# Batch schedule of the ternary weights, fillers in the last mLSTM batch, and the start of the FFN stage

**Profile.** One profiled execution on the slowest core, in us unless ns is written; L12 is line 12 of the kernel. 1 busy time (PEld: TensorE's weight loads), 2 busy tenths in 40 slices (PEclk: granted clock), 3 DMA queues, 4 the chain that ended last, 5 costly groups with the idle time before them and its releaser, 6 DMA issues. The chain is left out here.

```text
span 1393.6 us, 23357 instructions
## 1 busy us (share of the span) xinstructions
PE 1234.1 (89%) x7330; PEld 976.1 (70%) x7330; DVE 912.9 (66%) x1842; ACT 779.9 (56%) x1816; POOL 616.1 (44%) x636
## 2 busy tenths in 40 slices
PE   4999999999248999986789999999999999999688
PEld 3788888888024545444668888888888888888566
DVE  6577788883337777754766666676666667665375
ACT  3788777763146777773545555454545555555321
POOL 4224588886335666641323333333333333333143
PEclk9999999995569999997999999999999999999989
DMA  6345344442871111112210101001010101100043
GB/s 207 132 159 167 113 159 150 141 144 85 167 255 45 46 60 53 54 52 91 67 50 13 54 24 53 23 15 54 6 53 23 53 23 34 41 12 5 33 144 117
DMA packets 79423, 110.61 MB, mean 79 GB/s; under 512 B 33792, under 2 KB 37888, under 8 KB 79104
## 3 DMA queue, kind: packets, MB, share of 16 engines
q1 hardware_dynamic: 79360, 109.82, 24.2%
HBM read 75.20 MB, written 28.31 MB: 74 GB/s over the span
## 5 line engine op out<-in xcount | busy, mean ns | idle before, releaser
L1862 ACT ACTIVATE pr<-bank,s_nbias,q_scale 128x256 f32<-128x256 f32 x256 | 141.0, 561 | 207.3 <-DVE s_nbias L1695 207.3
L1791 POOL TENSOR_TENSOR pr<-pr,p_rden 128x512 f32<-128x512 f32 x64 | 99.0, 1547 | 193.4 <-DVE p_rden L1699 193.4
L1787 POOL TENSOR_TENSOR q_scale<-q_me,neg_half 128x4 f32<-128x4 f32 x64 | 64.7, 1010 | 119.6 <-DVE q_me L1678 119.6
L438 DVE SCALAR_TENSOR_TENSOR D<-bank,D 128x384 f32<-128x384 f32 x128 | 69.7, 553 | 72.8 <-PE bank L972 65.8
L1707 DVE TENSOR_TENSOR pT_lo<-bank,pT_hi 128x512 fp32r<-128x512 f32 x128 | 82.2, 683 | 51.2 <-ACT pT_hi L1871 49.4
L1780 POOL TENSOR_TENSOR q_sq<-q_raw 128x512 f32<-128x512 f32 x64 | 68.6, 1072 | 106.6 <-ACT q_raw L1850 106.6
L1923 PE MATMUL bank<-wo_hi,oT_hi 128*128 128x512 f32 x256 | 102.9, 402 | 9.3 <-DVE wo_lo L1644 7.1
L1699 DVE RECIPROCAL p_rden<-p_den 128x4 f32<-128x4 f32 x64 | 11.4, 178 | 152.0 <-ACT pr L1862 152.0
L1923 PE MATMUL bank<-wq_hi,a_xT_hi 128*128 128x512 f32 x256 | 106.9, 417 | 1.7 <-DVE a_xT_lo L1663 1.7
L1923 PE MATMUL bank<-wq_hi,a_xT_lo 128*128 128x512 f32 x256 | 102.1, 399 | 0.0
L1923 PE MATMUL bank<-pool_r,a_xT_hi 128*128 128x512 f32 x256 | 101.7, 397 | 0.0
(11 more groups left out here) (273 smaller groups left out, 3840.5 us busy)
## 6 DMA issues: line engine op xcount, KB each, us to landing
w_stage<-in_L_ffn_w SPq DMA_DIRECT2D x48, 512.0 KB, 3.7
w_int_scratch<-w_stage_int SPq DMA_DIRECT2D x24, 256.0 KB, 2.3
x_res<-in_x SPq DMA_DIRECT2D x8, 512.0 KB, 4.6
ctx_in<-in_ctx SPq DMA_DIRECT2D x8, 512.0 KB, 4.9
kT_scratch<-kT_out SPq DMA_DIRECT2D x8, 512.0 KB, 3.7
v_scratch<-v_out SPq DMA_DIRECT2D x8, 512.0 KB, 4.7
pool<-in_L_xattn_Wq SPq DMA_DIRECT2D x4, 1024.0 KB, 9.7
w_stage<-in_L_xattn_Wo SPq DMA_DIRECT2D x4, 1024.0 KB, 10.3
```

The costliest lines, as they stand in the source:

```text
L438: dve.scalar_tensor_tensor(out=d, in0=psS[i][:, 0:BLK], scalar=DH ** -0.5, in1=d, op0=ALU.mult, op1=ALU.mult).then_inc(s["C_rdy"], 1)
L1787: pool.tensor_tensor(q_scale[:, p, :], q_me[:], core.neg_half[:, 0:GH], ALU.pow).then_inc(s["q_rs"], 1)
L1791: pool.tensor_tensor(pr[:, GH // 2:], pr[:, GH // 2:], rden[:, GH // 2:].unsqueeze(2).to_broadcast([P, GH // 2, S]), ALU.mult).then_inc(s[ ...
L1862: last = act.activation(pr[:, h, :], psS[h // 2][:, (h % 2) * S:(h % 2 + 1) * S], ACT.Exp, bias=nbias[:, h:h + 1], scale=q_scale[:, p, h:h ...
```

**Starting point.**

| what | before |
| --- | --- |
| time, median of 3 | 1393.76 us (1393.09 to 1396.51) |
| time of the profiled execution | 1395.62 us |
| its span | 1393.6 us |
| busy: PE, DVE | 1234.1 us (89%), 912.9 us (66%) |
| busy: ACT, POOL | 779.9 us (56%), 616.1 us (44%) |
| DMA | 110.61 MB, mean 79 GB/s |

**Task.**

```python
# L0 mLSTM (q = layernorm(x), k = v = ctx), 16 heads of 32
C = (q k^T / sqrt(dh)) * D                      # D from the gates, causal
h = (C / (max(|sum C|, exp(-m)) + eps)) @ v
hn = (h - mu) * rsqrt(var + 1e-6) * ln_scale    # per head
x = x + tanh(g_xattn[0]) * hn
# L0 FFN: three weights of 2048 x 512, ternary
def weight_quant(w):
    scale = 1.0 / clip(mean(|w|), 1e-5, None)
    return clip(round(w * scale), -1, 1) / scale
h = silu(bitlinear(x, w1)) * bitlinear(x, w2)
x = x + tanh(g_ffn[0]) * bitlinear(h, w3)
# then L1: cross attention, and a linear layer with weights made of sigmoid planes
```

**Patch.** The sums move to windows 0 and 1, twelve chunks in each, and VectorE takes four of the twelve. The three passes move to windows 2 to 6, five chunks in each, so window 7 has none. Window 7 gets ten groups of four 128x512 matmuls (`filler`) whose result nobody reads, in heads 3 to 5 and 9 to 15. The first slices of W1 and W2 are loaded by two transposing loads in window 7, to the place of the gate weights. The head norm of the last batch leaves `phase1` and stands between the first statistics of `phase2`. In `phase2` the small vectors and the first planes are loaded ahead of the transposing loads.

```diff
-            "wg_hi": sb("wg_hi", [P, 2 * EC, P], F32R), "wg_lo": sb("wg_lo", [P, 2 * EC, P], F32R),
+            "wg_hi": core.wg[:, 0], "wg_lo": core.wg[:, 1],
...
-        SUM_AT = (1, 3, 5, 6, 8, 9, 12, 13)
+        SUMS = ((0, "d"), (1, "a"), (3, "a"), (5, "a"), (6, "a"), (6, "d"), (8, "a"), (9, "a"), (12, "a"), (12, "d"), (13, "a"), (14, "d"))
         ROUND_AT, CLIP_AT, SHIFT_AT = (2, 5, 8, 12, 13), (4, 8, 12, 14, 16), (3, 4, 7, 7, 9)
-        LAST_ROUND, LAST_CLIP, LAST_SHIFT = (2, 4, 6, 8), (4, 6, 8, 10), (3, 4, 5, 6)
-
-        def sum_chunk(b, k):
-            return 8 * b + SUM_AT.index(k) if b < 3 and k in SUM_AT else None
-
-        def pass_chunks(b, k, at, last, per):
+
+        def sum_engine(c):
+            return SUMS[c % 12][1]
+
+        def sums_of(c):
+            return sum(sum_engine(i) == sum_engine(c) for i in range(c + 1))
+
+        def sum_chunks(b, k, engine):
+            return [12 * b + i for i, at in enumerate(SUMS) if at == (k, engine)] if b < 2 else []
+
+        def pass_chunks(b, k, at, per):
 
             found = []
-            if 3 <= b < B - 1:
-                found += [5 * (b - 3) + i for i, at_k in enumerate(at) if at_k == k]
-            if 4 <= b:
-                found += [5 * (b - 4) + i for i, at_k in enumerate(at) if at_k == k + per]
-            if b == B - 1:
-                found += [5 * (B - 4) + i for i, at_k in enumerate(last) if at_k == k]
-            return found
+            if 3 <= b < B:
+                found += [5 * (b - 3) + i for i, at_k in enumerate(at) if at_k == k + per]
+            if 2 <= b < B - 1:
+                found += [5 * (b - 2) + i for i, at_k in enumerate(at) if at_k == k]
+            return [c for c in found if c < NC]
...
-                if b < 3:
-                    for i in range(6):
-                        load_weight(8 * b + 3 + i)
+                if b < 2:
+                    for i in range(8):
+                        load_weight(12 * b + 3 + i)
                     store(b)
-                    for i in range(6, 8):
-                        load_weight(8 * b + 3 + i)
+                    for i in range(8, 12):
+                        load_weight(12 * b + 3 + i)
                 elif b < B - 1:
-                    c = 5 * (b - 3)
+                    for i in range(5):
+                        c = 5 * (b - 2) + i
+                        if c < NC:
+                            store_weight(c)
+                            load_weight(NC + c + 3)
+                        if i == 1:
+                            store(b)
+                else:
+                    sp.wait_ge(s["gates"], B)
                     for i in range(2):
-                        store_weight(c + i)
-                        load_weight(NC + c + i + 3)
-                    store(b)
-                    for i in range(2, 4):
-                        store_weight(c + i)
-                        load_weight(NC + c + i + 3)
-                    store_weight(c + 4)
-                    load_weight(NC + c + 7)
-                else:
-                    for c in range(5 * (b - 3), NC):
-                        store_weight(c)
-                        load_weight(NC + c + 3)
+                        sp.wait_ge(s[f"w_st{i}"], 16 * NC // 2)
+                    for g in range(2):
+                        sp.dma_start_transpose(core.w_first[:, g], core.wq_d[g][0:SL, :]).then_inc(s["w_first"], 16)
                     store(b)
             sp.wait_ge(s["store"], 32 * B)
-            for i in range(2):
-                sp.wait_ge(s[f"w_st{i}"], 16 * NC // 2)
+            sp.wait_ge(s["w_first"], 32)
...
+            def weight_sum(c):
+                dve.wait_ge(s[f"w_ld{c % 3}"], 16 * (c // 3 + 1))
+                dve.tensor_reduce(w_asum[:, c // WQ, c % WQ:c % WQ + 1], w_buf[c % 3], AX.X, ALU.add, apply_absolute_value=True
+                                  ).then_inc(s["w_abs_d"], 1)
+
             def weight_totals():
-                dve.wait_ge(s["w_abs"], NC)
+                dve.wait_ge(s["w_abs_a"], 16)
+                dve.wait_ge(s["w_abs_d"], 8)
                 dve.tensor_reduce(w_tsum[:], w_asum[:], AX.X, ALU.add).then_inc(s["w_tsum"], 1)
...
-                    if b == 2 and k == 14:
+                    for c in sum_chunks(b, k, "d"):
+                        weight_sum(c)
+                    if b == 1 and k == 15:
                         weight_totals()
-                    if b == 2 and k == 15:
+                    if b == 2 and k == 0:
                         weight_scales()
-                    for c in pass_chunks(b, k, CLIP_AT, LAST_CLIP, NH):
+                    for c in pass_chunks(b, k, CLIP_AT, NH):
...
-            p = (B - 1) % 2
-            head_den(B - 1, p)
-            head_var(B - 1)
-            hs = h_raw[:, p, :, :, 0:DH]
-            h4 = h_n[:].rearrange("p (t h) d -> p t h d", t=TPB)
-            hx = h_n[:].rearrange("p (t h) d -> p t (h d)", t=TPB)
-            tail = Chain(dve, s["tail"])
-            dve.wait_ge(s["h_out"], B - 1)
-            tail.link(dve.tensor_tensor(h4, hs, w["ln_g"][:].rearrange("p (h d) -> p h d", h=NH).unsqueeze(1).to_broadcast([P, TPB, NH, DH]),
-                                        ALU.mult))
-            head_root(B - 1)
-            dve.wait_ge(s["h_root"], B)
-            tail.link(dve.tensor_tensor(h_n[:], h_n[:], h_rsi[:].unsqueeze(2).to_broadcast([P, TPB * NH, DH]), ALU.mult))
-            xs = core.x[:, TPB * (B - 1):, :]
-            tail.link(dve.tensor_tensor(xs, xs, hx, ALU.add))
...
-            head_square(B - 1, (B - 1) % 2)
-            head_log(B - 1)
...
+            def filler(b, p, k):
+
+                if k == 3:
+                    pe.wait_ge(s["kv_ev"], 4 * b + 2)
+                for c in range(EC):
+                    pe.matmul(psR[1 - p][:], cT_hi[:, p, c, 0:P], w["wkv_hi"][:, k % 2, c, :], start=(c == 0), stop=(c == EC - 1))
...
+                    if b == 2 and k == 0:
+                        weight_total()
...
+                    if not nxt and (3 <= k < 6 or 9 <= k):
+                        filler(b, p, k)
...
-            for k in range(NSL):
-                for g in range(2):
-                    sp.dma_start_transpose(w1T[:, :, g * FF + k * SL:g * FF + (k + 1) * SL], core.wq_d[g][k * SL:(k + 1) * SL, :]
-                                           ).then_inc(s[f"w_up{k}"], 16)
-            for k in range(NSL):
-                sp.dma_start_transpose(w3T[:, 4 * k:4 * k + 4, :], core.wq_d[2][:, k * SL:(k + 1) * SL]).then_inc(s["w_down"], 16)
...
+            for p in range(2):
+                load_planes(p, p)
+            for k in range(1, NSL):
+                for g in range(2):
+                    sp.dma_start_transpose(w_up(g, k), core.wq_d[g][k * SL:(k + 1) * SL, :]).then_inc(s[f"w_up{k}"], 16)
+            for k in range(NSL):
+                sp.dma_start_transpose(w3T[:, 4 * k:4 * k + 4, :], core.wq_d[2][:, k * SL:(k + 1) * SL]).then_inc(s["w_down"], 16)
...
-            for p in range(2):
-                load_planes(p, p)
...
+            tail = Chain(dve, s["tail"])
+            n_abs_s, n_den, n_inv, h_ss, h_sc, h_vr, h_ve, h_r0, h_rsi, e_norm_eps = (a[:] for a in core.h_small)
+            q = (B - 1) % 2
+            hr = core.h_raw[:, q]
+            hx = core.h_n[:].rearrange("p (t h) d -> p t (h d)", t=TPB)
+
+            def last_spread():
+                h4 = hr.rearrange("p t h d -> p (t h) d")
+                tail.link(dve.tensor_scalar(e_norm_eps, core.e_norm[:, q].rearrange("p t h -> p (t h)"), MLSTM_EPS, None, ALU.add))
+                tail.link(dve.scalar_tensor_tensor(out=n_abs_s, in0=h4[:, :, DH], scalar=-1.0, in1=h4[:, :, DH], op0=ALU.mult, op1=ALU.max))
+                tail.link(dve.scalar_tensor_tensor(out=n_den, in0=n_abs_s, scalar=MLSTM_EPS, in1=e_norm_eps, op0=ALU.add, op1=ALU.max))
+                tail.link(dve.reciprocal(n_inv, n_den))
+                dve.wait_ge(s["tail_sq"], 1)
+                tail.link(dve.tensor_reduce(h_ss, core.sq[:].rearrange("p t n (a d) -> p (t n a) d", d=DH), AX.X, ALU.add))
+                tail.link(dve.tensor_tensor(h_sc, h_ss, n_inv, ALU.mult))
+                tail.link(dve.scalar_tensor_tensor(out=h_vr, in0=h_sc, scalar=1.0 / DH, in1=n_inv, op0=ALU.mult, op1=ALU.mult))
+                dve.tensor_scalar(h_ve[:], h_vr[:], MLSTM_EPS, None, ALU.add).then_inc(s["tail_var"], 1)
+
+            def last_weight():
+                tail.link(dve.tensor_tensor(core.h_n[:].rearrange("p (t h) d -> p t h d", t=TPB), hr[:, :, :, 0:DH],
+                                            core.ln_g[:].rearrange("p (h d) -> p h d", h=NH).unsqueeze(1).to_broadcast([P, TPB, NH, DH]),
+                                            ALU.mult))
+
+            def last_add():
+                dve.wait_ge(s["tail_exp"], 1)
+                tail.link(dve.tensor_tensor(h_sc, h_r0, h_r0, ALU.mult))
```

(78 more changed lines are left out.)

**After the run.** The kernel now needs 2.7% less time.

The kernel after takes 1356.81 us (1355.32 to 1361.28, 4 runs), beside 1395.13 us before (1393.09 to 1398.2): a ratio of 0.9729, 95% interval 0.9698 to 0.9759. The change saves 38.3 us.

A forecast was written before the change was run, and what follows sets the result against it. From the last mLSTM window to the third FFN tile, TensorE at full speed was not the limit; its halved clock, the head norm and load waits were. 9 + 7.5 + 25 - 2.5 - 2 = 37 us saved: 1357 us, range 1346 to 1371.

The forecast's parts named there:

- the 37 us of the sum: Whole kernel: 9 + 7.5 + 25 - 2.5 - 2 = 37 us saved, so 1357 us.
- Clock of the last window: End of last mLSTM window, from about 312 us: with fillers holding the clock, 36 us become 27, saving 9.
- helps GpSimd and removes nothing else: Last mLSTM window: taking the weight passes out helps GpSimd only; no saving of its own was counted.
- Head norm out of the first stage: Boundary before the FFN stage: moved under the first tile's norm, the head norm gives back about 7.5 us.
- First hidden tile turned (transposed) at 31 us in place of 56: FFN stage start: vectors and planes first remove ScalarE's waits; turned after about 31 us, not 56, saving 25 at most.
- The last slices of W1 and W2: FFN stage: eight transposes at 2.4 us each, so W1 and W2 are complete about 22 us after the start.
- 2.5 us given back by the next layer's weights: FFN stage: the other layer's weights, still queued ahead of the third planes, give 2 to 3 us back.
- 2 us for the denser sums of the first two windows: Windows 0 and 1: the denser sums cost about 2 us through VectorE's waits for loads.
- the slower end that the prediction named: Windows 0 and 1: late loads make gaps, TensorE falls to 0.50, gain cancelled, about 1398 us; slower had chance 0.03.

**Why the prediction was right, and where it was not.**

The whole: 1357 us was forecast and 1356.81 us measured. The large terms held in size. The reason given for one of them fell, and two small terms came out otherwise than forecast. That the total agrees to 0.2 us is luck: the saving came out 1.3 us above the 37 us of the sum, and the time before, 1395.13 us, 1.4 us above the 1393.76 us from which it was taken.

The main cause, 17 to 18 of the 38.3 us, is the order of the loads at the start of the FFN stage. ScalarE waited there first for the small vectors (18.5 us) and then for the first planes (8.8 us), which stood in the queue behind twelve transposing loads, the planes behind 6 MB of weights too, and its rounding of the first hidden tile stands behind both waits. With nothing but vectors and planes moved ahead of the transposing loads the kernel before fell from 1395.24 to 1376.84 us. With these loads in their old order the kernel after rose from 1356.81 to 1374.04 us.

**Clock of the last window: 36 us shall become 27, 9 us saved.** The size was right: from the window's fifth head to its end it takes 29.2 us in place of 37.8, which is 8.6 us, and the granted clock is 1.00 throughout, beside a mean of 0.52. The cause was only half right. The prediction said that taking the weight passes out of this window "helps GpSimd and removes nothing else", and that step failed. Without the fillers but with the passes gone, the same stretch took 33.7 us with the clock at 0.50 from the fourth microsecond on, so 4.1 us are there without the fillers and 4.5 us came with them. 2.7 of the 4.1 are time in which TensorE stood idle before. With the fillers but with the passes kept, the stretch took 40.3 us and the kernel 1397.16 us, no gain at all. What I had overlooked stands in the trace of before: ScalarE waits 12.1 us in this window for loads of weight chunks, ahead of the decays that TensorE needs. Fillers placed between the heads can't fill such a gap, because by the code they stand behind the same wait in TensorE's order. In that kernel TensorE was busy for 2.83 of 5.00 us in one stretch, at a clock of 0.50, and the clock came back only some 10 us later.

The parts of this term were off and cancelled. The prediction took 26 to 28 us of busy time, 14 at the full clock, about 10 us of fillers, and gaps to make up 27. The 25.91 us are those behind 320 us; from 309.9 us on it is 35.1. Measured in after are 17.5 us of the window's own work, 11.7 us of fillers and no gap.

**Head norm out of the first stage: 7.5 us.** Right. The boundary went from 9.2 to 1.4 us, which is 7.8. With the head norm put back alone the boundary was 9.2 us again, the kernel took 1365.73 us, 8.9 us more, and the FFN stage was no shorter (32.9 us to the first turn, beside 32.6).

**First hidden tile turned (transposed) at 31 us in place of 56, at most 25 us saved.** Right in size and in what sets it: from the start of the FFN stage it takes 32.6 us in place of 56.1, which is 23.5 us. The last slices of W1 and W2, forecast for 22 us, were waited for until 23.5 us after the start of the stage:

```profile
370.26 1.89 PE L1507 MATMUL bank<-w1T,f_xqT 128*128 128x512 bf16 x4 [1.52 <-DMA w1T<-w_int_scratch]
```

The order gives 17.4 of the 23.5 us (38.7 us to the first turn with the order alone), and the difference of 6.1 fits the two transposing loads that went into the last window, since without them TensorE waits 5.69 us for the first slice of W1; no run moved them alone. The prediction took the vectors' wait of 18.5 us and the planes' wait of 8.8 us away together, and only together do they give this. With the vectors early and the planes late the kernel took 1373.33 us, beside 1374.04 us with both late, since the whole time went over into the wait for the planes (19.04 us). The other half, planes early and vectors late, was not run. By the waits of the kernel with both late it would turn the tile at about 42.8 us (an estimate), 10 us later than in after.

What makes late planes late is the queue more than the transfer. In the kernel with only the planes late their first load was issued 35.2 us after the start of the stage, because the transposing loads held the queue for 23.9 us and the weights of the next layer, 6 MB, for 7.9. Behind these weights the planes' loads then took 9.7 and 10.7 us to land (medians of the two groups of loads), and ScalarE had them 47.5 us after the start. Ahead of the transposing loads, as in after, they took 4.3 and 3.9 us. The Trainium skill, page "DMA: Bandwidth & Descriptors", section "Queues, rings and completion order", says that each DMA engine takes the descriptors of a ring in order. The 10.7 us beside 3.9 agree with that, and they would agree as well with transfers that only share the bandwidth, which no run here tells apart.

**2.5 us given back by the next layer's weights.** Not seen. After is 33.7 us ahead at the first turn and 34.0 us at the end, and ScalarE doesn't wait for the third planes.

**2 us for the denser sums of the first two windows, through VectorE's waits for loads.** The size was near, the way was not seen: in the profile of after VectorE has no wait for a load from 38 to 120 us. In the profiles with the new sums and an ordinary start, the squaring of the head norm of batch 6, in the last window, begins at 310.1, 310.5, 311.5 and 311.6 us, with the old sums at 309.9 to 310.0 us: 0.1 to 1.7 us later. TensorE has a gap of 0.40 us at the border of windows 1 and 2 in all five profiles with the new sums, behind VectorE's work on the weight totals, which now stands there. The row of it, in after without fillers:

```profile
115.72 0.66 PE L879 MATMUL bank<-ident,xln 128*128 128x128 f32 x4 [0.40 <-DVE w_mean L487]
```

In three of the five the clock is near 0.6 in the 4 us behind it, and the two ordinary ones of these are the two late ones (311.5 and 311.6). That is the slower end that the prediction named, a fall of the clock in these windows, in a very small form and not from late loads.

The terms together: 17.4 + 6.1 + 7.8 + 8.6 = 39.9 us, less 0.1 to 1.7, is 38.2 to 39.8, and 38.3 us is measured.

**What to carry to other kernels.**

When two waits for transfers follow one another on an engine, the later landing hides the earlier one: moving one load alone may gain nothing, and both have to go ahead of what the first tile doesn't need yet. Price filler matmuls with their own time: here 11.7 us of them gave back 16 us of clock in a stretch without gaps, and 13.5 us of them gave back 12.5 where TensorE stood behind another engine's wait. So take such waits out of the stretch first and measure the fillers then. A tail of small dependent instructions behind the last matmul of a stage (8 us here) was free under the first tile of the next stage, where VectorE waits for GpSimd anyway.

**What I had not expected of the hardware.**

A copy of 128x128 on VectorE took 4.38 us in the profiled execution of after, and 0.23 us in that of before, with the same data. The instruction in after, then in before:

```profile
L545 DVE COPY sq<-k_hat x1: 4382/4382/4382, 11.1 to 11.1; 128x128 f32<-128x128 f32 x1
```

```profile
L537 DVE COPY k_sq<-k_hat x1: 226/226/226, 11.2 to 11.2; 128x128 f32<-128x128 f32 x1
```

GpSimd's timeline in after at that time:

```profile
11.09 0.30 POOL L661 MEMSET ones_row<- 16x256 f32 x1
11.35 1.85 POOL L662 MEMSET v_aug<- 128x2112 f32 x1
13.14 1.79 POOL L663 MEMSET sel<- 96x2048 bf16 x1
14.89 0.52 POOL L664 MEMSET ms<- 96x512 bf16 x1
```

The copy began at 11.11 us and ended at 15.49, just behind the last of these (15.41). In before it began at 11.18 and was through when the long memset began at 11.60. The short memset of ones_row, in before, beside its row in after above:

```profile
11.27 0.39 POOL L669 MEMSET ones_row<- 16x256 f32 x1
```

In after that memset began 0.02 us ahead of the copy and took 0.30 us. In before and in the six other profiles the copy was first, by 0.08 to 0.09 us, and the memset took 0.39. The Trainium skill, page "SBUF — State Buffer", section "Who interferes with whom", says that copies of VectorE can take a pair of ports that it shares with GpSimd, and that "the other fully blocks"; the 4.38 us and the 0.39 beside 0.30 agree with that, and here the block held through several instructions of GpSimd in a row. No run tested it by itself. In the six other profiles too the copy took 0.23 us, so this is a matter of a tenth of a microsecond at the start, and not of the change. In the profiled execution of after it was followed by some us at a lower clock, and the first window began 4.3 us late (the first masked block on VectorE at 43.84 us, 39.54 before). So its span of 1359.6 us stands above the other executions of after, and the two spans differ by 34.0 us where the medians differ by 38.3.

The same gap of TensorE does not always cost the clock. The stretches at the border of windows 1 and 2, in after without fillers and then in after with the head norm put back, whose code is the same up to there:

```profile
112.00:116.00 4.00, 3.60 (x33) 3.04 (x33) 3.90 (x10) 2.28 (x4) 0.63 (x1) 1.00 0.91 330
116.00:120.00 4.00, 4.00 (x22) 3.51 (x21) 3.31 (x4) 1.68 (x4) 2.20 (x2) 0.63 0.76 263
```

```profile
112.00:116.00 4.00, 3.60 (x33) 3.04 (x32) 3.89 (x9) 2.28 (x4) 0.47 (x1) 1.00 0.85 311
116.00:120.00 4.00, 4.00 (x30) 3.32 (x29) 3.31 (x4) 2.83 (x7) 2.50 (x2) 1.00 0.81 261
```

TensorE is busy for 3.60 of 4.00 us in both. Behind it the clock is 0.63 in one and 1.00 in the other, which is most of the 1.4 us between them at the squaring of head norm 6 (311.5 and 310.1).
